# One graph-network layer: the node stage worked in 50 groups inside the edge chunks

### What does this kernel compute?

```python
e = (edge_attr @ We).reshape(-1, HEADS, C)
qi = q[tgt]
kj = k[src] + e
vj = v[src] + e
alpha = jnp.sum(qi * kj, axis=-1) / math.sqrt(C)
amax = jax.ops.segment_max(alpha, tgt, num_segments=n)
ex = jnp.exp(alpha - amax[tgt])
den = jax.ops.segment_sum(ex, tgt, num_segments=n)
a = ex / (den[tgt] + 1e-08)
agg = jax.ops.segment_sum(a[:, :, None] * vj, tgt, num_segments=n)
out = agg.reshape(n, HC) @ Wp + bp + residual          # node stage from here
o = _layernorm(out, ln2_g, ln2_b)
o = gelu(o @ W1 + b1) @ W2 + b2
return x + (o + out)
```

### What was edited?

`wp`, `w1` and the other weights are as before; `b2` becomes a last row of `w2`, against a row of ones in `hT`. The nodes are cut into 50 groups of 250 contiguous rows (`GN`), two rows to a partition. Step c of the edge stage, from c = 4, also works group c-4: ScalarE packs it from `acc` at the start of the step, TensorE projects it, VectorE's `dve_centre` follows batch 0 and `dve_normalise` batch 1, TensorE transposes it in batch 2, and the two layers of the network lie in the scan. The last two groups are worked with and after the sums of the last chunk. The mean and variance come from `bn_stats` and `bn_aggr`. GpSimd has no part in the node stage any more. The node work takes PSUM bank 6, so that the sums have one bank where they had two (`AB`). SyncE loads and stores one group in each chunk's turn. A flag also makes sure that the edges of a group lie in chunks that are done; otherwise the wide path runs with the node stage behind it, as before. The old node block (`LAG = 3`, 25 groups) is removed.

```diff
+GT = 2
+GN = GT * NP
+NGRP = N // GN
+LAG = 4
...
+        oo, on, ob, fin = (block_of(i * GS) for i in range(4))
...
+        pr_ps = banks[6][0:NP, 0:H * GT * (C + 1)].rearrange("p (h t c) -> p h t c", h=H, c=C + 1)
+        oT_bank = banks[6][0:C, 512 - GN:512]
+        hid_bank = banks[6][0:C, 0:GN]
+        y_bank = banks[6][0:NP, GN:GN + GS]
...
+        def group_load(sp, g):
+            if later(g):
+                sp.wait_ge(ob_ready, g)
+            sp.dma_start(hb[:, :, :], rows_of(h_rows, g)).then_inc(g_in, 16)
+            sp.dma_start(xb[:, :, :], rows_of(x, g)).then_inc(g_in, 16)
+        def group_store(sp, g):
+            sp.wait_ge(fin_ready, g + 1)
+            sp.dma_start(rows_of(out, g), fin).then_inc(out_done, 16)
+        def act_pack(act, g):
+            if later(g):
+                act.wait_ge(pr_ready, g)
+            nc.scalar.activation(st[:, :, :], acc[0:Z, :, bass.ds(g * GN, GN)], ACT.Copy).then_inc(st_ready, 1)
+        def pe_project(pe, g):
+            pe.wait_ge(st_ready, g + 1)
+            if later(g):
+                pe.wait_ge(fin_ready, g)
+            for h in range(H):
+                for t in range(GT):
+                    last = nc.tensor.matmul(pr_ps[:, h, t, :], st[:, h, t::GT], vmat[:, h, :], start=True, stop=True)
+            last.then_inc(pr_ready, 1)
+        def pe_turn(pe, g):
+            wait_apart(pe, norm_ready, g + 1)
+            for t in range(GT):
+                last = nc.tensor.transpose(oT_bank[:, t * NP:(t + 1) * NP], on[:, t, :], ident[0:NP, 0:NP])
+            last.then_inc(oT_ps, 1)
+        def pe_first(pe, g):
+            wait_apart(pe, oT_sb, g + 1)
+            nc.tensor.matmul(hid_bank, w1[:, :], oT[:, :], start=True, stop=True).then_inc(hid_ps, 1)
+        def pe_second(pe, g):
+            pe.wait_ge(hid_sb, g + 1)
+            for t in range(GT):
+                last = nc.tensor.matmul(y_bank[:, t * C:(t + 1) * C], hT[:, t * NP:(t + 1) * NP], w2[:, :], start=True, stop=True)
+            last.then_inc(y_ps, 1)
+        def act_deviation(act, g):
+            act.wait_ge(var_ready, g + 1)
+            nc.scalar.activation(sd, mv[:, :, 1], ACT.Sqrt, bias=eps_col[0:NP, :]).then_inc(sd_ready, 1)
+        def act_turned(act, g):
+            act.wait_ge(oT_ps, g + 1)
+            nc.scalar.activation(oT[:, :], oT_bank, ACT.Copy).then_inc(oT_sb, 1)
+        def act_hidden(act, g):
+            nc.scalar.preload_act_table(ACT.Gelu)
+            act.wait_ge(hid_ps, g + 1)
+            nc.scalar.activation(hT[0:C, :], hid_bank, ACT.Gelu, bias=b1c[:, :]).then_inc(hid_sb, 1)
+        def dve_centre(dve, g):
+            n = [0]
+            def link(ins):
+                n[0] += 1
+                ins.then_inc(dve_c, 1)
+            def joined(behind=0):
+                dve.wait_ge(dve_c, g * LINKS + (n[0] - behind))
+            dve.wait_ge(pr_ready, g + 1)
+            link(nc.vector.tensor_scalar(den, pr_ps[:, :, :, C], 1e-8, None, ALU.add))
+            dve.wait_ge(g_in, g * 32 + 32)
+            link(nc.vector.tensor_tensor(hb[:, :, :], hb[:, :, :], rows[0:NP, :].unsqueeze(1).broadcast_to([NP, GT, C]), ALU.add))
+            joined(1)
+            link(nc.vector.reciprocal(den_r, den))
+            joined()
+            for h in range(H):
+                for t in range(GT):
+                    if h:
+                        joined(1)
+                    link(nc.vector.scalar_tensor_tensor(oo[:, t, :], pr_ps[:, h, t, 0:C], den_r[:, h, t:t + 1],
+                                                        oo[:, t, :] if h else hb[:, t, :], ALU.mult, ALU.add))
+            for t in range(GT):
+                joined(1)
+                link(nc.vector.bn_stats(stats[:, t, :], oo[:, t, :]))
+            wait_apart(dve, dve_c, g * LINKS + (n[0] - 1))
+            link(nc.vector.bn_aggr(mv[:, 0, :], stats[:, 0, :]))
+            wait_apart(dve, dve_c, g * LINKS + (n[0] - 1))
+            nc.vector.bn_aggr(mv[:, 1, :], stats[:, 1, :]).then_inc(var_ready, 1)
+            nc.vector.tensor_tensor(ob, oo, xb[:, :, :], ALU.add).then_inc(ob_ready, 1)
+            assert n[0] == LINKS - 1, n[0]
+        def dve_normalise(dve, g):
+            dve.wait_ge(sd_ready, g + 1)
+            nc.vector.reciprocal(rstd, sd).then_inc(dve_c, 1)
+            dve.wait_ge(dve_c, g * LINKS + LINKS)
+            for t in range(GT):
+                last = nc.vector.tensor_scalar(on[:, t, :], oo[:, t, :], mv[:, t, 0:1], rstd[:, t:t + 1], ALU.subtract, ALU.mult)
+            last.then_inc(norm_ready, 1)
+        def dve_finish(dve, g):
+            dve.wait_ge(y_ps, g + 1)
+            dve.wait_ge(ob_ready, g + 1)
+            if later(g):
+                dve.wait_ge(out_done, g * 16)
+            nc.vector.tensor_tensor(fin, y_bank.rearrange("p (t c) -> p t c", c=C), ob, ALU.add).then_inc(fin_ready, 1)
...
+            streamed = span is not None
+            AB = 1 if streamed else 2
...
                 pe.wait_ge(wmat_ready, c * NB + (b + 1))
-                if not (isinstance(c, int) and c == 0 and b < 2):
-                    pe.wait_ge(acc_added, c * (NB * PB) + (b - 1) * PB)
+                if not (isinstance(c, int) and c == 0 and b < AB):
+                    pe.wait_ge(acc_added, c * (NB * PB) + (b - AB + 1) * PB)
                 for t in range(BT):
                     w = t // TB
-                    last = nc.tensor.matmul(ag_ps[b % 2][0:Z, w * H * W:(w + 1) * H * W], z[:, par * K + b * BT + t, :],
+                    last = nc.tensor.matmul(ag_ps[b % AB][0:Z, w * H * W:(w + 1) * H * W], z[:, par * K + b * BT + t, :],
                                             wmat[:, b % 2, t * H * W:(t + 1) * H * W],
                                             start=(t % TB == 0), stop=(t % TB == TB - 1))
                 last.then_inc(tiles_summed, BT)
...
-            def pe_scan(pe, c):
+            def pe_scan(pe, c, g=None):
...
                 nc.tensor.transpose(sn_ps[0:R, 0:T], alpha[:, :, :].rearrange("p h k -> p (h k)"), ident[:, :])\
...
+                if g is not None:
+                    pe_first(pe, g)
                 wait_apart(pe, top_ready, c + 1)
...
                 nc.tensor.transpose(ends[:, :, 1], top[:, T - 1:T], ident[0:R, 0:R]).then_inc(ends_ready, 1)
+                if g is not None:
+                    pe_second(pe, g)
                 wait_apart(pe, ends_top, c * H + H)
...
-            def pe_step(pe, c, par, half, sums=True):
+            def pe_step(pe, c, par, half, sums=True, g=None):
                 wait_apart(pe, meta_in[par], half * 64 + 64)
                 v = windows(ENG.PE, keys[:, par, :], 0, 1 if span else PB)
+                if g is not None:
+                    pe_project(pe, g)
                 for b in range(NB):
                     pe_scores(pe, c, par, half, b, v)
+                    if g is not None and b == 2:
+                        pe_turn(pe, g)
                     if sums:
                         pe_sums(pe, c - 1, 1 - par, b)
                     if b + 1 < NB:
                         v = windows(ENG.PE, keys[:, par, :], b + 1, 1 if span else PB)
                     pe_scores_end(pe, c, par, half, b)
-                pe_scan(pe, c)
+                pe_scan(pe, c, g)
...
             def tensor(pe):
                 pe_step(pe, 0, 0, 0, sums=False)
+                if streamed:
+                    for c in range(1, LAG):
+                        pe_step(pe, c, c % 2, c // 2)
+                    over_chunks(pe, LAG, lambda c, par, half: pe_step(pe, c, par, half, g=c - LAG), CHUNKS - 2)
+                    for c in (CHUNKS - 2, CHUNKS - 1):
...
+                    pe_project(pe, NGRP - 2)
+                    for b in range(NB):
+                        pe_sums(pe, CHUNKS - 1, 1, b)
+                    pe_turn(pe, NGRP - 2)
+                    pe_first(pe, NGRP - 2)
+                    pe_second(pe, NGRP - 2)
+                    pe_group(pe, NGRP - 1)
+                    return
...
-            def act_step(act, c, par, half):
+            def act_step(act, c, par, half, g=None):
+                if g is not None:
+                    act.wait_ge(acc_added, (c - 1) * (NB * PB))
+                    act_pack(act, g)
                 for b in range(NB):
...
+                    if g is not None and b == 1:
+                        act_deviation(act, g)
+                    if g is not None and b == NB - 1:
+                        act_turned(act, g)
+                        act_hidden(act, g)
+                        nc.scalar.preload_act_table(ACT.Exp)
...
+            def act_group(act, g):
+                act_pack(act, g)
+                act_deviation(act, g)
+                act_turned(act, g)
+                act_hidden(act, g)
             def scalar(act):
                 act_step(act, 0, 0, 0)
+                if streamed:
+                    for c in range(1, LAG):
+                        act_step(act, c, c % 2, c // 2)
```

(180 more changed lines are left out.)

175 lines of the change are left out of this document (removed).

### Where does the old version spend its time?

The page is one execution under the profiler, slowest core; times in us unless marked ns, Lnnn a source line. Parts: engine busy times, 40 slices in busy tenths (PEclk is TensorE's granted clock), DMA queues, the critical chain, the costliest instruction groups (busy, mean ns, idle before and its releaser), DMA issues. The chain is left out here.

```text
span 2489.1 us, 39552 instructions
## 1 busy us (share of the span) xinstructions
PE 1647.7 (66%) x10601; PEld 1498.1 (60%) x10601; DVE 1271.9 (51%) x3603; ACT 509.9 (20%) x947; POOL 1715.3 (69%) x1761
## 2 busy tenths in 40 slices
PE   1386767666675757566666666666666666656998
PEld 0285657666565656565656565656565666655776
DVE  5745544545454545454544444444545454545664
ACT  2421111111111111111111111111111111113564
POOL 3577777777777777777777777777777777751221
PEclk7656766666676767676767676766666666665555
DMA  5412222222222222222222222222222222210111
GB/s 150 123 32 40 44 38 42 40 40 40 40 40 39 42 37 42 38 42 38 42 39 41 38 42 38 42 41 41 39 42 38 42 40 40 40 24 28 45 45 40
DMA packets 313075, 110.25 MB, mean 44 GB/s; under 512 B 265082, under 2 KB 284662, under 8 KB 313042
## 3 DMA queue, kind: packets, MB, share of 16 engines
q0 software_dynamic: 53248, 54.63, 12.3%
q1 hardware_dynamic: 251492, 49.86, 10.4%
q10 hardware_dynamic: 8302, 5.36, 0.8%
HBM read 96.70 MB, written 13.01 MB: 44 GB/s over the span
## 5 line engine op out<-in xcount | busy, mean ns | idle before, releaser
L822 POOL DMA_INDIRECT z<-table,idx x1664 | 1626.7, 978 | 513.0 <-issue 503.8
L561 PE MATMUL bank<-uwin,zT 97*128 (+1 forms) x3328 | 501.7, 314 | 1.1
L543 PE MATMUL bank<-ident,z 128*97 128x128 f32 x1664 | 318.0, 353 | 267.7 <-DMA z<-table,idx 267.6
L561 PEld LDWEIGHTS bank<-uwin,zT 97*128 97x128 f32 x3328 | 479.5, 229 | 14.1 <-issue 5.2
L697 DVE TENSOR_TENSOR prod<-bank,pick 128x512 f32<-128x512 f32 x208 | 143.8, 691 | 651.6 <-PE bank L561 633.5
L543 PEld LDWEIGHTS bank<-ident,z 128*97 128x97 f32 x1664 | 279.3, 225 | 284.4 <-DMA z<-table,idx 284.4
L572 PEld LDWEIGHTS bank<-wmat,z 128*97 128x97 f32 x3328 | 423.2, 217 | 2.3 <-DVE wmat L678 2.2
L572 PE MATMUL bank<-wmat,z 128*97 128x64 f32 x3328 | 421.6, 296 | 1.8 <-DVE wmat L678 1.8
L629 ACT ACTIVATE zT<-bank 97x512 f32<-97x512 f32 x416 | 237.4, 595 | 373.8 <-PE bank L543 369.7
L687 DVE TENSOR_TENSOR acc<-acc,bank 97x64 f32 x832 | 182.2, 219 | 87.6 <-PE bank L572 2.8
L626 ACT ACTIVATE uwin<-bank 97x256 f32<-97x256 f32 x208 | 79.7, 383 | 623.3 <-PE bank L529 621.8
(11 more groups left out here) (155 smaller groups left out, 1298.1 us busy)
## 6 DMA issues: line engine op xcount, KB each, us to landing
z<-table,idx POOLq DMA_INDIRECT x1664
z<-in_edge_attr SPq DMA_DIRECT2D x207, 128.0 KB, 2.4
acc<-in_x SPq DMA_DIRECT2D x4, 700.0 KB
h_rows<-acc SPq DMA_DIRECT2D x4, 700.0 KB
table<-acc SPq DMA_DIRECT2D x4, 700.0 KB
z<-h_rows SPq DMA_DIRECT2D x25, 112.0 KB
z<-in_x SPq DMA_DIRECT2D x25, 112.0 KB
out<-wmat SPq DMA_DIRECT2D x25, 112.0 KB
```

The lines of the kernel that those rows point to most:

```text
L543: last = nc.tensor.transpose(zt_ps[bank][0:Z, i * T:(i + 1) * T], z[:, k, :], ident[:, :])
L561: last = nc.tensor.matmul(sc_ps[b % 2][:, t * H * W:(t + 1) * H * W], zT[:, b % 2, t * T:(t + 1) * T], cut[w], start=True, stop=True)
L822: pool.indirect_dma_start(z[:, par * K + k, 0:C], None, table, bass.IndirectOffsetOnAxis(ap=idx[:, par, k:k + 1], axis=0))\
```

### How long did it take before?

| | before |
|---|---|
| median of three runs | 2490.54 us (2489.07 to 2493.11) |
| span of the profiled execution | 2489.1 us |
| TensorE busy | 1647.7 us, 66% |
| VectorE busy | 1271.9 us, 51% |
| ScalarE busy | 509.9 us, 20% |
| GpSimd busy | 1715.3 us, 69% |

### Did it help?

Change in run time: +8.4%.

The changed kernel takes 2701.42 us in the median of four runs (2697.79 to 2707.61), the kernel before 2491.82 us in the runs beside it: 1.084 times as long, 95% interval 1.082 to 1.086. It is slower by some 210 us.

A forecast was written before the change was run, and what follows sets the result against it. GpSimd's gathers were taken to bound the kernel up to the node stage. About 2290 us with all node work hidden, plus 2.7 us a step (130 us over 48 steps), made 2420 us, range 2310 to 2530.

The forecast's parts named there:

- The gain: End of kernel: separate node stage (225 us) goes, some 25 us of tail returns; about 2290 us if every step is hidden.
- The bound: Up to the node stage: GpSimd's gathers set 40.9 us a chunk; TensorE's 5.4 us wait in each is room for work.
- Pack and projection: In a step, before the first scores: estimated at 2.4 us.
- The centring: On VectorE behind batch 0, about twelve small operations: estimated at 3.3 us a step.
- The wait for one bank: Sums and scores of batches 2 and 3 start only after the addition of the batch before: some 1 us each.
- The node layers in the scan's gaps: The network's layers lie in gaps of the scan in each step: estimated to cost nothing.
- The normalising and the transposes behind it: In a step, the normalising and the transposes that wait for it: estimated at 1.5 us.
- The step that failed: Per step: about 9 us against 5.4 us of room, 3.5 us over, partly regained by faster batch 3 scores: 2.7 us.
- The way named as the strongest to a slower end: TensorE idles behind the normalising, batches 2 and 3 run slow, 6 us a step over: 2578 us; slower had chance 0.29.

### Why was the prediction wrong?

**What happened.** The change slowed the kernel from 2491.8 to 2701.4 us because TensorE's clock stayed at its low level through most of each step. Two waits that the change put between TensorE's batches bring it about: the sums of the edge stage have one PSUM bank in place of two, so that each batch waits for the addition of the last; and the node group's transposes stand in batch 2, where the normalising is not yet done. With two banks and the transposes one batch later, all else of the change in place, the kernel took 2269.7 us, 9% less than before, and the mean granted clock was 0.684 instead of 0.556. With both waits left in, but filled with 2,688 useless transposes, it took 2454.2 us, at 0.746. The same 10,651 matmuls kept TensorE busy for 2103.2 us in the changed kernel and for 1652.5 us without the two waits: 451 us more, against 438 us between the two spans. The two waits themselves were only 52.4 us and 69.3 us over the changed kernel's run.

**The gain was right.** The prediction put the separate node stage at 225 us, a tail for the last groups at 25 us, and the end with all node work hidden at about 2290 us. Behind the last chunk's weights 243.5 us became 36.4 us, and the version without the two waits ended at 2269.7 us.

**The bound was right for the kernel before, and was expected to hold too far.** GpSimd's gathers of source rows set 40.9 us a chunk there, and TensorE idled 5.4 us of each while it waited for them. In the changed kernel a chunk takes 49.5 us, and GpSimd waits for TensorE's sums.

**Most single pieces were about right, one was not.** Pack and projection were put at 2.4 us before the first scores; they took 2.4 us (the weights end at 1240.07 us, the windows begin at 1242.49). The centring was put at 3.3 us and took 2.3 us (1203.87 to 1206.13). The wait for one bank was put at 1 us a batch; it is 0.42 us at the low level and was 1.35 us at the high one. The node layers in the scan's gaps were put at nothing; from the scan's first transpose to the weights it was 8.4 us before and 8.8 us after. The normalising and the transposes behind it were put at 1.5 us: at the low level TensorE waits 0.82 us there, but with two banks, in a step at the high level, it waited 5.10 us. So this term was too small by over 3 us a step for the speed that the sum took TensorE to have. At the low level, where the changed kernel ran, the waits do not add up to the loss.

**The step that failed** was what the sum did with TensorE's speed: it let the speed rise, where the clock fell. The terms, 9.2 us together and called about 9, against 5.4 us of room made some 3.5 us, and of this some was to come back, since TensorE would no longer idle ahead of batch 3 and its 16 score matmuls would take 1.99 us there instead of 3.62 us: 2.7 us a step. The idle time ahead of batch 3 did go (238.5 us over 44 chunks before, 0.0 us after), but the speed fell instead of rising, in nearly all batches: 403 ns a score matmul on average where it was 314 ns. A batch of TensorE's work alone (windows, transposes, sums, scores) adds up to 0.63 + 1.04 + 1.51 + 1.99 = 5.2 us at the high level; at the low one a batch follows the last after 9 to 10 us. So the step was 49.5 - 40.9 = 8.6 us over the gathers' pace, not 2.7 us, and all steps together became 420 us longer. The way named as the strongest to a slower end, TensorE idling behind the normalising so that later batches run at the low rate, named the right mechanism for one of the two waits: with two banks, where that wait stands alone, the kernel took 2524.8 us, near the 2578 us given for it. It left out the one bank, whose wait goes with the low level as well (2547.6 us with one bank and the transposes a batch later).

**Neither wait is the cause alone.** Taking away only the bank's wait gave 2524.8 us, only the other 2547.6 us, both 2269.7 us, 101 us more of a gain than the two single gains add up to. In the kernel before, with its separate node stage, one bank cost 33 us (2526.0 us): there TensorE's 5.4 us of idle time a chunk still took most of it up.

The Trainium skill, on the page "TensorE: Matmul & The Clock Gate", section "A second HAM failure mode: psum-queue depth-cycling", tells of a kernel that cycles through PSUM banks and whose short idle times between groups of matmuls make the clock go up and down between its two levels. This case's traces agree in part: a wait of 1.35 us stood at the fall from the high level to the low one, and waits of 0.42 us went with the low one; but the clock then stayed low (0.556 on average) more than it went up and down. What holds the level down once it has fallen, and what brings it up again, is not settled here. The kernel with one bank and the transposes a batch later stays at the low level over 27 us with TensorE almost without a gap, and the old node stage ran at a granted clock of 0.50 from 2300 us to the end, with TensorE busy 179 of those 189 us.

### What carries over to other kernels?

Work that is moved into an engine's idle time, while another engine sets the pace, should not put new waits between that engine's pieces of work. Here waits of 0.4 to 1.4 us a batch went with TensorE's low clock, and a batch of score matmuls took 3.62 us in place of 1.99 us. Before moving work, price TensorE's part at the low level and see whether it still fits. If it does not, keep a second buffer, and place each dependent piece where its input has long been ready (here one batch later). Useless matmuls in the waits are a cheap test of whether the clock is what was lost.

### What did the runs show that was not expected?

Added work made a kernel faster: with 2,688 transposes without use in TensorE's waits the changed kernel went from 2701.4 to 2454.2 us.

VectorE stalls at the start of every second step of the changed kernel, with nothing named that it waits for; before, it does not. Timeline of the kernel after:

```profile
1289.95 0.43 DVE L876 TENSOR_TENSOR pick<-iota,rel_b 128x256 f32<-128x256 f32 x1 [2.74 <-issue]
...
1292.48 0.69 DVE L894 TENSOR_TENSOR wmat<-pick,wexp 128x512 f32<-128x512 f32 x1 [2.10 <-issue]
```

An instruction queue (q14) moved 130 packets instead of 17, and the loop turns every second step, so that instructions fetched anew in each turn are the likely reason; this is not shown, no run took it away. The Trainium skill's page "Runtime: NRT & Kernel Launch", section "Instruction fetch mechanics", says that a taken branch to a target outside the code then held forces a fetch of it, and a stall; the packets agree. In the fastest version, with two banks and the transposes a batch later, the stall is still there, and its steps still keep the gathers' pace (40.7 us a chunk), so there it costs little.
